# A bidirectional LSTM stage with the gates' partial products added in PSUM and a narrower transpose

**Profile.** One profiled execution on the slowest core, in us unless ns is written; L12 is line 12 of the kernel. 1 busy time (PEld: TensorE's weight loads), 2 busy tenths in 40 slices (PEclk: granted clock), 3 DMA queues, 4 the chain that ended last, 5 costly groups with the idle time before them and its releaser, 6 DMA issues. The chain is left out here.

```text
span 891.1 us, 14822 instructions; the slowest of 8 cores (870.3 to 891.1 us)
## 1 busy us (share of the span) xinstructions
PE 638.1 (72%) x5729; PEld 464.8 (52%) x5729; DVE 581.5 (65%) x1439; ACT 342.3 (38%) x908; POOL 93.6 (11%) x169
## 2 busy tenths in 40 slices
PE   4795365576999886665656565666599589799777
PEld 2585255465889772222222222222299349798666
DVE  1377799757744528888888888888821455365643
ACT  2234655124657663333333333333333334222233
POOL 0000155211231200000000000000000000630200
PEclk9897589888888878899999999999989798899979
DMA  9990000001132138000000000000099002595200
GB/s 265 334 351 19 0 0 1 0 1 65 49 113 95 48 117 286 1 1 2 1 2 1 2 2 2 1 1 2 1 283 307 0 1 89 120 273 175 64 0 5
DMA packets 13744, 68.66 MB, mean 77 GB/s; under 512 B 1520, under 2 KB 4970, under 8 KB 10474
## 3 DMA queue, kind: packets, MB, share of 16 engines
q1 hardware_dynamic: 13674, 67.72, 23.4%
HBM read 67.56 MB, written 0.15 MB: 76 GB/s over the span
## 5 line engine op out<-in xcount | busy, mean ns | idle before, releaser
L1587 PE MATMUL banks<-region,el_ht 128*32 128x512 f16 x3136 | 194.0, 391 | 121.8 <-DVE el_ht L1642 118.9
L1587 PEld LDWEIGHTS banks<-region,el_ht 128*32 128x32 f16 x3136 | 76.0, 98 | 239.6 <-DVE el_ht L1642 167.8
L1604 ACT ACTIVATE el_z<-el_z,wh_scale 128x96 f32<-128x96 f32 x196 | 64.6, 350 | 180.3 <-DVE el_z L1622 180.3
L1622 DVE TENSOR_REDUCE el_z<-el_zt 128x96 f32<-128x480 f32 x98 | 64.9, 706 | 1.7
L1622 DVE TENSOR_REDUCE el_z<-region 128x96 f32<-128x480 f32 x98 | 64.2, 697 | 0.0
L2183 PE MATMUL banks<-h,region 128*128 128x196 f32 x320 | 60.6, 341 | 1.8 <-DMA region<-in_m_w 1.5
L2183 PEld LDWEIGHTS banks<-h,region 128*128 128x128 f32 x320 | 56.6, 199 | 2.5 <-issue 1.8
L1237 PE MATMUL banks<-region 128*128 128x196 f32 x256 | 55.3, 377 | 0.2 <-ACT region L1348 0.2
L1237 PEld LDWEIGHTS banks<-region 128*128 128x128 f32 x256 | 51.3, 222 | 1.5 <-issue 0.9
L829 PE MATMUL banks<-region,ident 128*128 128x196 f32 x128 | 29.9, 386 | 26.4 <-POOL region L928 22.8
L2244 DVE TENSOR_TENSOR region<-m_sg,banks 128x392 f32<-128x392 f32 x40 | 22.5, 561 | 32.9 <-ACT m_sg L2232 32.9
(11 more groups left out here) (412 smaller groups left out, 1186.6 us busy)
## 6 DMA issues: line engine op xcount, KB each, us to landing
region<-in_m_w SPq DMA_DIRECT2D x16, 960.0 KB, 12.9
region<-in_moe_w SPq DMA_DIRECT2D x4, 2048.0 KB, 25.0
region<-in_el_wi SPq DMA_DIRECT2D x8, 1024.0 KB, 4.9
region<-in_el_wh SPq DMA_DIRECT2D x4, 2048.0 KB, 31.2
region<-in_eb_w SPq DMA_DIRECT2D x4, 1920.0 KB, 16.7
region<-m_comb SPq DMA_DIRECT2D x16, 392.0 KB
region<-in_ef_w SPq DMA_DIRECT2D x4, 1024.0 KB, 8.7
region<-m_comb SPq DMA_DIRECT2D x16, 98.0 KB
```

What stands on the lines that cost most here:

```text
L1587: mm = pe.matmul(ps[32 * j:32 * j + 32, d, 0:WIDE], ht[d][:, k, 32 * e:32 * e + 32], parts[:, d, k, e, j, :, :], start=(n == 0), stop=(n = ...
L1604: act.activation(z[d][:, gate], z[d][:, gate], ACT.Sigmoid, scale=unscale).then_inc(s_gate[d], 1)
L1622: dve.tensor_reduce(z[d][:, gate].rearrange("p (x r) -> p x r", r=R), zt[d][:, gate.start // R:gate.stop // R, :, :].rearrange("p x w r -> ...
```

**Starting point.**

| | before |
|---|---|
| three runs, us | 882.81, 886.84, 890.71 (median 886.84) |
| profiled execution, slowest core | span 891.1 us |
| spans of the eight cores | 870.3 to 891.1 us |
| first to last product of the recurrent stage (L1587) | 329.4 to 642.0 us |
| last state of the recurrent stage (L1642) | starts at 646.4 us |
| 340 to 646 us: PE busy | 186.34 us, granted clock 0.98 |
| 340 to 646 us: DVE busy | 269.46 us |
| 340 to 646 us: ACT busy | 103.08 us |
| 340 to 646 us: POOL busy | 0.00 us |

**Task.**

```python
def _lstm_dir(x, Wi, Wh, b):
    def step(carry, xt):
        h, c = carry
        zg = xt @ Wi + h @ Wh + b
        i, f, g, o = jnp.split(zg, 4, axis=-1)
        c = jax.nn.sigmoid(f) * c + jax.nn.sigmoid(i) * jnp.tanh(g)
        h = jax.nn.sigmoid(o) * jnp.tanh(c)
        return ((h, c), h)
    _, hs = lax.scan(step, (h0, h0), jnp.swapaxes(x, 0, 1))
...
hf = _lstm_dir(h, wif, whf, bf)
hb = _lstm_dir(h[:, ::-1], wibk, whbk, bbk)[:, ::-1]
mem = jnp.concatenate([hf, hb], axis=-1)
```

**Modification.** The weight columns are ordered so that the two float16 parts of a gate's weights are two products of 256 columns into the same PSUM columns, in place of one product of 512. What is transposed is therefore 256 columns wide. VectorE adds the two parts of the state and then `zx`; the fifth plane and ScalarE's copies into it are gone. i, f, g go through one tanh with half the scale (a sigmoid is (1 + tanh of half) / 2), o through a sigmoid. The cell, kept multiplied by 2 to the power of t + 1, lies beside g, so that one operation makes both of its products. The first step takes `zx` alone and has no product. VectorE's order is rewritten: direction 1's transpose and sum stand between direction 0's cell and its new state. In `experts_front` one more scale (half of the unscaling factor) is made beside the five that were there.

```diff
+        PLAIN, DOUBLED, UNSCALE, Z_PLAIN, Z_DOUBLED, HALF_UNSCALE = range(6)
...
+                                      (Z_DOUBLED, inverse, 28), (HALF_UNSCALE, power, -29)):
...
     R = NE * BATCH
     G1 = EH * R
     COLS = 4 * G1
-    PLANES = 5
-    PARTED = (slice(G1, COLS), slice(0, G1))
-    WIDE = 2 * 256
+    O, INNER = slice(0, G1), slice(G1, COLS)
+    IN_KEEP, NEW_OLD = slice(G1, 3 * G1), slice(3 * G1, 5 * G1)
+    WIDE = 256
     HSTEP = 32 + BATCH
-    zx, unscale = core.zx(), core.wh_scale[:, 2:3]
+    zx, unscale, half_unscale = core.zx(), core.wh_scale[:, 2:3], core.wh_scale[:, 5:6]
     parts = core.r4[:, 0:WH_BLOCKS * WH_BLOCK].bitcast(F16).rearrange(
-        "p (d k e x j c) -> p d k e j x c", d=2, k=EH, e=NE, j=4, c=64)
+        "p (d k e x j w u) -> p d k e j w x u", d=2, k=EH, e=NE, j=4, w=2, u=32)
...
-        spare = core.r4[:, WH_BLOCKS * WH_BLOCK:]
-        zt = [planes.rearrange("p (x w r) -> p x w r", w=PLANES, r=R) for planes in (spare[:, 0:PLANES * COLS], sb("zt1", [D, PLANES * COLS])[:, :])]
-        ht, z = both("ht", [D, EH, NE * HSTEP], F16), both("z", [D, COLS])
-        cell, kept, tc = both("cell", [D, G1]), both("kept", [D, G1]), both("tc", [D, G1])
+        turned = both("turned", [D, 2 * COLS])
+        ht, z = both("ht", [D, EH, NE * HSTEP], F16), both("z", [D, COLS + G1])
+        pair, tc = both("pair", [D, 2 * G1]), both("tc", [D, G1])
...
+        tiles = lambda ap: ap.rearrange("p (x r) -> p x r", r=R)
...
             @block.tensor
             def _(pe):
                 pe.wait_ge(s_zero, 1)
+                for t in range(1, NPOS):
+                    for d in range(2):
+                        pe.wait_ge(s_h[d], t)
+                        for n in range(EH * NE):
+                            k, e = divmod(n, NE)
+                            for w in range(2):
+                                for j in range(4):
+                                    mm = pe.matmul(ps[32 * j:32 * j + 32, d, 0:WIDE], ht[d][:, k, 32 * e:32 * e + 32], parts[:, d, k, e, j, w, :, :],
+                                                   start=(n == 0 and w == 0), stop=(n == EH * NE - 1 and w == 1), tile_position=(0, 32 * j))
+                        mm.then_inc(s_mm[d], 1)
+            @block.scalar
+            def _(act):
+                def squash(t, d):
+                    if t:
+                        act.wait_ge(s_z[d], t)
+                    take = lambda cols: z[d][:, cols] if t else zx[:, d, at(0, d), cols]
+                    act.activation(z[d][:, INNER], take(INNER), ACT.Tanh, scale=half_unscale).then_inc(s_gate[d], 1)
+                    act.activation(z[d][:, O], take(O), ACT.Sigmoid, scale=unscale).then_inc(s_gate[d], 1)
+                def cell_tanh(t, d):
+                    act.wait_ge(s_c[d], t + 1)
+                    act.activation(tc[d][:, :], z[d][:, COLS:COLS + G1], ACT.Tanh, scale=2.0 ** -(t + 1)).then_inc(s_tc[d], 1)
+                act.preload_act_table_set("sigmoid_and_others")
                 for t in range(NPOS):
                     for d in range(2):
-                        if t:
-                            pe.wait_ge(s_h[d], t)
-                        for n in range(EH * NE):
-                            k, e = divmod(n, NE)
-                            for j in range(4):
-                                mm = pe.matmul(ps[32 * j:32 * j + 32, d, 0:WIDE], ht[d][:, k, 32 * e:32 * e + 32], parts[:, d, k, e, j, :, :],
-                                               start=(n == 0), stop=(n == EH * NE - 1), tile_position=(0, 32 * j))
-                        mm.then_inc(s_mm[d], 1)
-            @block.scalar
-            def _(act):
-                def lay_out_input(t, d):
-                    if t:
-                        act.wait_ge(s_z[d], 2 * t)
-                    act.copy(zt[d][:, :, PLANES - 1, :], zx[:, d, at(t, d), :].rearrange("p (x r) -> p x r", r=R)).then_inc(s_zx[d], 1)
-                for d in range(2):
-                    lay_out_input(0, d)
-                for t in range(NPOS):
-                    for d in range(2):
-                        for i, gate in enumerate(PARTED):
-                            act.wait_ge(s_z[d], 2 * t + i + 1)
-                            act.activation(z[d][:, gate], z[d][:, gate], ACT.Sigmoid, scale=unscale).then_inc(s_gate[d], 1)
-                        act.wait_ge(s_c[d], t + 1)
-                        act.activation(tc[d][:, :], cell[d][:, :], ACT.Tanh).then_inc(s_tc[d], 1)
-                        if t + 1 < NPOS:
-                            lay_out_input(t + 1, d)
+                        squash(t, d)
+                        cell_tanh(t, d)
             @block.vector
             def _(dve):
                 def turn(t, d):
-                    dve.wait_ge(s_mm[d], t + 1)
-                    dve.transpose(zt[d][:, :, 0:PLANES - 1, :].rearrange("p x w r -> p x (w r)"),
-                                  ps[:, d, 0:WIDE].rearrange("p (x c) -> p x c", c=(PLANES - 1) * R)).then_inc(s_turned[d], 1)
-                def gates(t, d):
-                    dve.wait_ge(s_turned[d], t + 1)
-                    dve.wait_ge(s_zx[d], t + 1)
-                    for gate in PARTED:
-                        dve.tensor_reduce(z[d][:, gate].rearrange("p (x r) -> p x r", r=R),
-                                          zt[d][:, gate.start // R:gate.stop // R, :, :].rearrange("p x w r -> p x r w"),
-                                          AX.X, ALU.add).then_inc(s_z[d], 1)
+                    dve.wait_ge(s_mm[d], t)
+                    dve.transpose(turned[d][:, :], ps[:, d, 0:WIDE]).then_inc(s_turned[d], 1)
+                def sum_parts(t, d):
+                    both_parts = turned[d][:, :].rearrange("p (x w r) -> p x w r", w=2, r=R)
+                    dve.wait_ge(s_turned[d], t)
+                    dve.tensor_tensor(tiles(z[d][:, 0:COLS]), both_parts[:, :, 0, :], both_parts[:, :, 1, :], ALU.add).then_inc(s_sum[d], 1)
+                def add_input(t, d):
+                    dve.wait_ge(s_sum[d], t)
+                    dve.tensor_tensor(z[d][:, 0:COLS], z[d][:, 0:COLS], zx[:, d, at(t, d), :], ALU.add).then_inc(s_z[d], 1)
                 def new_cell(t, d):
-                    i, f, g = (z[d][:, G1 * x:G1 * (x + 1)] for x in (1, 2, 3))
                     dve.wait_ge(s_gate[d], 2 * t + 1)
-                    dve.scalar_tensor_tensor(g, g, -0.5, i, ALU.add, ALU.mult).then_inc(s_in[d], 1)
-                    dve.tensor_tensor(kept[d][:, :], cell[d][:, :], f, ALU.mult).then_inc(s_in[d], 1)
-                    dve.wait_ge(s_in[d], 2 * t + 2)
-                    dve.scalar_tensor_tensor(cell[d][:, :], g, 2.0, kept[d][:, :], ALU.mult, ALU.add).then_inc(s_c[d], 1)
-                def new_state(t, d):
-                    o, kept_at = split(z[d][:, 0:G1]), mem[:, d, at(t, d), :, :, :]
+                    dve.scalar_tensor_tensor(pair[d][:, :], z[d][:, IN_KEEP], 1.0, z[d][:, NEW_OLD], ALU.add, ALU.mult).then_inc(s_in[d], 1)
+                    dve.wait_ge(s_in[d], t + 1)
+                    dve.scalar_tensor_tensor(z[d][:, COLS:COLS + G1], pair[d][:, 0:G1], 2.0 ** t, pair[d][:, G1:2 * G1], ALU.mult, ALU.add).then_inc(s_c[d], 1)
+                def state_parts(t, d):
                     dve.wait_ge(s_gate[d], 2 * t + 2)
                     dve.wait_ge(s_tc[d], t + 1)
-                    for dst in (state(d, 0), kept_at):
-                        dve.scalar_tensor_tensor(dst, o, STATE_SCALE, split(tc[d][:, :]), ALU.mult, ALU.mult).then_inc(s_parts[d], 1)
+                    for dst in (state(d, 0), mem[:, d, at(t, d), :, :, :]):
+                        dve.scalar_tensor_tensor(dst, split(z[d][:, O]), STATE_SCALE, split(tc[d][:, :]), ALU.mult, ALU.mult).then_inc(s_parts[d], 1)
+                def second_part(t, d):
                     dve.wait_ge(s_parts[d], 2 * t + 2)
-                    dve.tensor_tensor(state(d, 1), kept_at, state(d, 0), ALU.subtract).then_inc(s_h[d], 1)
+                    dve.tensor_tensor(state(d, 1), mem[:, d, at(t, d), :, :, :], state(d, 0), ALU.subtract).then_inc(s_h[d], 1)
                 for d in range(2):
-                    dve.memset(cell[d][:, :], 0.0)
+                    dve.memset(z[d][:, COLS:COLS + G1], 0.0)
                     ins = dve.memset(ht[d][:, :, :], 0.0)
                 ins.then_inc(s_zero, 1)
                 dve.wait_ge(s_zero, 1)
-                turn(0, 0)
                 for t in range(NPOS):
-                    gates(t, 0)
+                    if t:
+                        turn(t, 0)
+                        sum_parts(t, 0)
+                        add_input(t, 0)
                     new_cell(t, 0)
-                    new_state(t, 0)
-                    turn(t, 1)
-                    gates(t, 1)
+                    if t:
+                        turn(t, 1)
+                    state_parts(t, 0)
+                    if t:
+                        sum_parts(t, 1)
+                    second_part(t, 0)
+                    if t:
```

(39 more changed lines are left out.)

**Effect.** Change in run time: -7.1%.

The changed kernel takes 825.42 us (median of four runs, 816.07 to 829.29) against 884.96 us for the kernel before (median of four). The medians differ by 59.5 us. One of the changed kernel's four runs, 829.29 us, was in a slower state, in which some cores have a lower granted clock, and the ratios in this document leave such runs out. The ratio is 0.929 with a 95% interval of 0.922 to 0.936, so the kernel is 7.1% faster, about 63 us.

A forecast was written before the change was run, and what follows sets the result against it. It took VectorE's order of work to bound the recurrent stage, then the loop through TensorE. Steps falling from 6.38 to about 4.95 us save 48 x 1.43 = 69 us, giving 818 us, range 806 to 837.

The forecast's parts named there:

- VectorE's transpose and sums: Recurrent stage, VectorE: transpose from 0.71 to about 0.44 us; two reductions (1.32 us) become two additions of 0.29 us each.
- Twice as many products of half the width: Recurrent stage, TensorE: 64 pairs of weight load and product need about 1.6 us, fitting barely into the batch's 1.91.
- the feared case: Recurrent stage, TensorE: narrow products cost as much as wide; batch 3.8 us, step about 6.85, kernel 910; slower had 0.04.
- A step would fall from 6.38 to about 4.95 us: Recurrent stage, both directions: one direction's loop takes about 4.85 us, and the other direction's work between makes about 4.95.
- the 69 us that were forecast: Recurrent stage: 48 steps, each 1.43 us shorter, save 69 us.
- The loop of direction 1: Recurrent stage, one direction: batch 1.91 us, transpose to activation 1.11, activation to next batch 1.80, together about 4.85.
- VectorE's own work: Recurrent stage: VectorE's work for both directions falls to roughly 4 us, so it no longer sets the step.
- the loop through TensorE: Recurrent stage: this loop becomes the limit of a step, with two batches filling 3.8 us of it.
- The first step's batch, transposes and sums: Start of the recurrent stage: the first step drops this work; no size was given.

**Why the prediction was right in its main sum, and where it was not.**

The main cause of the measured gain is that VectorE has half as many columns of partial products to transpose and to add up, since TensorE now adds the two weight parts in PSUM at next to no cost of its own. With this alone put into the kernel before, a step of the recurrence fell from 6.38 to 5.12 us and the kernel to 832.3 us, 0.934 of its time; with everything else of the change but not this, a step took 6.82 us and the kernel 905.8 and 918.1 us in two runs (888.8 before on the same chip). With VectorE's old order of work in the changed kernel a step took 5.19 us in place of 5.00, so the new order adds 0.19 us; the single tanh, the shorter cell and the separate additions gave nothing without it (5.19 us against 5.12).

- *VectorE's transpose and sums would fall to 0.44, 0.29 and 0.29 us.* They measured 0.45, 0.28 and 0.29. The Trainium skill, "VectorE: DVE Perf Modes", section "The TRN2 errata", gives a float32 addition of N columns as (N + 151) cycles at 0.96 GHz, an estimate of 291 ns for 128; the trace agrees, with means of 288 and 292 ns.
- *Twice as many products of half the width would fit into the same batch.* Two batches of 64 took 3.93 us, against 1.91 us for one of 32 before. So the feared case, a narrow wave costing as much as a wide one, did not come.
- *A step would fall from 6.38 to about 4.95 us.* It fell to 5.00, so 48 steps gave 66 us in place of the 69 that were forecast. The loop of direction 1 measured 1.22 us from transpose to activation, 1.79 from there to the next batch and 1.99 from the batch's start to the next transpose, where 1.11, 1.80 and 1.91 had been added up (to "about 4.85"; they make 4.82). (The prediction named the two directions the wrong way round: the transposes into the tile `el_zt` are direction 1's. The distances that it read are the same.)
- *VectorE's own work would be about 4 us, which leaves the loop through TensorE as the limit.* This step failed. The operations of a step do add up to 4.0 us, but busy time is not the length of an in-order program: with half of each batch left out the step only went from 5.00 to 4.94 us on average, and VectorE's operations with their waits for ScalarE alone fill 4.88 us. TensorE's loop adds the last 0.12 to 0.13 us, and more when its clock is low: at a granted clock of 0.81 the changed kernel's step took 5.42 us on core 7, where the kernel before took 6.40 at the same 0.81, hardly more than its 6.38. The prediction did not see that the two limits lie so close, so it is in part luck that 4.95 came near: with a slightly longer program on VectorE the forecast loop would not have set the step.
- *Nothing was set aside for the load of the next stage's weights.* While that load runs, TensorE halts in the middle of batches for up to 2.7 us. On core 0 the four steps there took 4.9 us more than four of 5.00; on core 3 three took 6.5 us more. With the load put off to the middle of the stage the halts moved there.
- *The first step's batch, transposes and sums were mentioned but not in the sum.* They gave some 4 us: on core 0 the stage's 317.3 us less 48 x 6.38 leave 11.1 us for the rest, and 252.0 less 48 x 5.00 and less 5.2 us by which some steps were longer leave 6.8.

On core 0 the forecast's 69 us thus lose 3 to the step and 5 to the long steps and gain 4 from the first step, which makes the 65 us that the stage got shorter there; it was 62 to 65 across the cores. Outside the stage the two kernels take nearly the same: 324.2 us ahead of it and 236.4 behind it before, 325.8 and 236.7 after (means of the eight cores). So of the 7 us by which the measured 825 us lie above the forecast of 818, 4 are the stage's, and the rest lies within the spread of 816 to 829 us of the changed kernel's runs.

The halts are TensorE waiting for instructions, as far as the traces can show it. A step is 128 weight loads and as many products, 256 instructions; over the whole kernel the instruction queue moved 68 packets and 1.11 MB in place of 45 and 0.74 MB, about 16.3 KB each, one packet per step in this stage; all halts stand at one place in the step's stream, 44 products from its end, and end 0.8 to 1.6 us after such a packet. Kernels with half as many instructions per step had the same load and on none of the eight cores such a halt: those with products of 512 columns, and, in steps of 4.94 us, the changed kernel with half of its products left out. The Trainium skill, "Runtime: NRT & Kernel Launch", section "Instruction fetch mechanics", says that instructions come in blocks of 16 KiB, 256 of them, through a DMA queue of the engine's own, mostly hidden; the packets agree, and under the load they were not hidden here.

**What to carry to other kernels.**

Where partial results have to pass a transpose or an elementwise engine, add them up in PSUM first: twice the products at half the width cost TensorE next to nothing in a steady step here (3.93 us for two batches against twice 1.91), and each column saved is saved in every later pass. When an in-order engine is relieved, compare the next limit with the length of its program with its waits, not with its busy time. And a stream with more instructions per microsecond met a full DMA load worse here, 256 TensorE instructions per 5.00 us with halts and 128 per 4.94 us with none, so look at the stretch where such a load runs before counting a steady step for every step.

**What the runs showed of the hardware.**

- TensorE took 256 columns in four column groups nearly as fast per column as 512, with a weight load for each product: two batches of 64 products in 3.93 us against 1.91 us for one of 32 wide ones.
- Under the late load of 7.7 MB (DMA share 0.95 at a mean 314 GB/s on core 3 from 446 to 471 us), TensorE went on after its halts at 456.71, 464.28 and 471.85 us, 7.57 us apart each time, where a step of 256 instructions needs only 5.00; the packets of its instruction queue had ended 1.36, 1.30 and 1.43 us before.
- A reduction's time per element read differed with the number of values that go into one result: over three planes the forms of 288 and 96 elements took 470 and 251 ns, 1.14 ns per further element; over five planes those of 480 and 160 took 986 and 423 ns, 1.76 ns per further element.
- With half of its products left out, the stage ran at a lower granted clock in many batches (0.66 to 0.84 in stretches of 10 us, against 1.00 from 400 to 490 us with all of them), and a mean product from 400 to 560 us took 356 ns, against 273 in the same stretch of the changed kernel.
